# First attention of a fused layer kernel: values ahead of scores, half of a projection moved behind the scores, a bias added in place

## The edit

`v0` goes ahead of `s0` and the second half of the projection, `out 1`, behind both; the projection was between `q0` and `s0`. Because banks are taken in the order of the steps, `v0` and `s0` also exchange banks. GpSimd now adds `b_out` to the residual `xs` in place, after the third layernorm has read it (step `norm`, l == 2), instead of into `xb` (the memory of `p0`) after the last `down`. With `xb` gone, `s0` on VectorE no longer waits for the last projection add (`out_kept`).

```diff
-    s += b("out", 0) + a("q0") + a("ctx_split") + setup("quant_w", 1) + b("out", 1) + setup("qkv_split")
-    s += a("s0") + a("v0") + setup("quant_w", 2) + a("v1", 0, 0) + a("v1", 0, 1) + a("v1", 1, 0) + b("norm3")
+    s += b("out", 0) + a("q0") + a("ctx_split") + setup("quant_w", 1) + setup("qkv_split")
+    s += a("v0") + a("s0") + b("out", 1) + setup("quant_w", 2) + a("v1", 0, 0) + a("v1", 0, 1) + a("v1", 1, 0) + b("norm3")
...
-        xb = p0
...
-            def down(g, t):
-                if t == TILES - 1:
-                    pool.wait_ge(*kept_at(g, "down", (t,)))
-
-                    pool.wait_ge(out_kept.semaphore, out_kept.at(g - 1, 2))
-                    pool.tensor_tensor(xb[:, :, :], xs[:, :, :], repeated(bo[:, :], TILES), ALU.add)\
+            def norm(g, l):
+                if l == 2:
+                    pool.wait_ge(normed.semaphore, normed.at(g, 3))
+                    pool.tensor_tensor(xs[:, :, :], xs[:, :, :], repeated(bo[:, :], TILES), ALU.add)\
                         .then_inc(bias_done.semaphore, 1)
...
                 dve.wait_ge(mask0_loaded.semaphore, mask0_loaded.at(g, 2))
-                dve.wait_ge(out_kept.semaphore, out_kept.at(g - 1, 2))
                 dve.scalar_tensor_tensor(flat(p0[:, :, :]), src, D ** -0.5, flat(mask0_s[:, :, :]),
                                          ALU.mult, ALU.add).then_inc(done, 1)
...
                 dve.tensor_tensor(flat(x3[:, 2 * half:2 * half + 2, :]), hbank[:, half, 0:2 * D],
-                                  flat(xb[:, 2 * half:2 * half + 2, :]), ALU.add).then_inc(out_kept.semaphore, 1)
+                                  flat(xs[:, 2 * half:2 * half + 2, :]), ALU.add).then_inc(out_kept.semaphore, 1)
```

More of the change, by code:

```diff
@@ L460, in area_free @@
                 pool.wait_ge(w1_lo_done.semaphore, 1)
-            run({"qkv_split": qkv_split, "ffn_weights": ffn_weights, "consts": consts_wait, "down": down, "ctx_split": ctx_split,
+            run({"qkv_split": qkv_split, "ffn_weights": ffn_weights, "consts": consts_wait, "norm": norm, "ctx_split": ctx_split,
                  "turn3": turn3, "y": mix, "area_free": area_free}, pool)
```

## What the kernel has to compute

```python
x = x + attention0(layernorm(x), ctx, mask0)     # one head of 128; scores, softmax, values
x = x + ffn0(layernorm(x))                       # FP4 quantised gate / up / down
x = x + attention1(layernorm(x), ctx, mask1)     # 16 heads of 64; ... @ Wout.T + b_out
x = x + experts(layernorm(x))                    # 8 experts, all computed, gated by entmax

def attention0(x, ctx, mask):
    q, k, v = x @ Wq.T, ctx @ Wk.T, ctx @ Wv.T
    w = softmax(q @ k.T / sqrt(128) + mask)
    return w @ v
```

## Where the time went without the edit

| | before |
|---|---|
| median of 3 runs | 1897.03 us (1894.96 to 1897.38) |
| the profiled execution, its own time | 1895.33 us |
| its span in the profile | 1893.3 us |
| TensorE, matmul (PE) busy | 1822.8 us (96%) |
| TensorE, weight load (PEld) busy | 1595.4 us (84%) |
| VectorE (DVE) busy | 1401.7 us (74%) |
| ScalarE (ACT) busy | 1014.5 us (54%) |
| GpSimd (POOL) busy | 375.9 us (20%) |
| granted TensorE clock | 0.989 of full speed |

### One profiled run, no edit

How to read it: one execution, slowest core, us unless ns; L and a number is a source line. 1 busy time by engine, 2 the same in 40 slices (tenths; PEclk the granted TensorE clock), 3 DMA queues, 4 the chain that set the end, 5 groups by cost and what they waited for, 6 DMA issues and landing times. The chain is left out here.

```text
span 1893.3 us, 40617 instructions
## 1 busy us (share of the span) xinstructions
PE 1822.8 (96%) x16315; PEld 1595.4 (84%) x16315; DVE 1401.7 (74%) x4047; ACT 1014.5 (54%) x1833; POOL 375.9 (20%) x326
## 2 busy tenths in 40 slices
PE   5689999999999999999999999999999999999988
PEld 4579888888988889888888988889888888988877
DVE  7877687776877777787776877777787776877741
ACT  4354556546464554556546464554556556465533
POOL 2002111121212212111121212212111221212213
PEclk8799999999999999999999999999999999999989
DMA  5000000000000000000000000000000000000000
GB/s 192 1 16 1 7 17 2 22 1 15 8 2 22 2 22 1 7 17 2 22 1 18 6 1 22 2 22 1 7 16 2 22 1 19 5 2 7 1 7 6
DMA packets 33322, 25.97 MB, mean 14 GB/s; under 512 B 10416, under 2 KB 30192, under 8 KB 32880
## 3 DMA queue, kind: packets, MB, share of 16 engines
q1 hardware_dynamic: 33136, 23.38, 4.0%
HBM read 19.18 MB, written 4.19 MB: 12 GB/s over the span
## 5 line engine op out<-in xcount | busy, mean ns | idle before, releaser
L1108 PEld LDWEIGHTS ybank<-w2s,ht 128*128 128x128 f32 x4096 | 500.1, 191 | 26.8 <-issue 7.7
L1108 PE MATMUL ybank<-w2s,ht 128*128 128x128 f32 x4096 | 519.1, 276 | 0.0
L558 ACT ACTIVATE ht<-hbank,b1s 128x512 f32<-128x512 f32 x512 | 348.4, 687 | 312.3 <-PE hbank L899 306.6
L453 POOL TENSOR_TENSOR setup_area<-setup_area,gates 128x512 f32<-128x512 f32 x128 | 134.3, 1049 | 1192.0 <-DVE setup_area L883 1192.0
L897 PE MATMUL hbank<-x_hi,w_hi 128*128 128x512 f32 x512 | 228.9, 447 | 1.3
L468 ACT ACTIVATE p1t<-bank 64x512 f32<-64x512 f32 x256 | 151.6, 592 | 106.0 <-PE bank L1059 104.6
L898 PE MATMUL hbank<-x_lo,w_hi 128*128 128x512 f32 x512 | 202.7, 396 | 0.0
L899 PE MATMUL hbank<-x_hi,w_lo 128*128 128x512 f32 x512 | 201.8, 394 | 0.0
L780 DVE TENSOR_TENSOR s<-bank,mask_s 128x512 f32<-128x512 f32 x128 | 88.2, 689 | 126.0 <-PE bank L1050 77.4
L457 POOL TENSOR_TENSOR setup_area<-setup_area 128x512 f32<-128x512 f32 x128 | 171.1, 1336 | 10.0
L468 ACT ACTIVATE qt<-bank 128x512 f32<-128x512 f32 (+1 forms) x192 | 105.7, 559 | 96.7 <-PE bank L1001 61.0
(11 more groups left out here) (189 smaller groups left out, 3256.3 us busy)
## 6 DMA issues: line engine op xcount, KB each, us to landing
x_in<-in_x SPq DMA_DIRECT2D x16, 256.0 KB, 2.9
ct<-in_ctx_t SPq DMA_DIRECT2D x16, 256.0 KB, 3.2
out<-setup_area SPq DMA_DIRECT2D x16, 256.0 KB, 2.3
mask_s<-in_mask SPq DMA_DIRECT2D x32, 64.0 KB, 2.9
w2s<-in_w SPq DMA_DIRECT2D x1, 2048.0 KB, 10.8
setup_area<-in_w SPq DMA_DIRECT2D x1, 2048.0 KB, 9.1
mask_u<-in_mask SPq DMA_DIRECT2D x16, 64.0 KB, 3.2
v<-in_wkv_t SPq DMA_DIRECT2D x1, 512.0 KB, 4.2
```

Of the source, the lines that this page charges most:

```text
L453: pool.tensor_tensor(y, y, wide(gates[:, :, e], D), ALU.mult).then_inc(y_weighed.semaphore, 1)
L558: act.activation(ht[:, n % HT_SLOTS, :], hbank[:, n % 2, :], ACT.Relu, bias=b1s[:, n:n + 1])\
L1108: mm = pe.matmul(ybank[:, e % 2, tok(t)], ht[:, n % HT_SLOTS, tok(t)], w2s[:, n, :], start=(f == 0 and t == 0), stop=(f == FC - 1 and t == ...
```

## Forecast, written ahead of the run

TensorE, 96% busy, was taken to bound the kernel; 1897.0 less 12.5 us for the pt0 wait plus 1.6 us for q0t gave 1886.1, and a little for the restart made it 1885.5 us, between 1880 and 1892.

## Timing with the edit

Faster: a run takes 0.81% less time than it did.

The changed kernel takes 1881.16 us (median of 4 runs, 1879.63 to 1882.92), against 1897.2 us before (median of 4 runs, 1894.96 to 1897.73). The ratio is 0.9919, with a 95% interval of 0.9907 to 0.9932: 0.8% or 16.0 us faster. The profiled execution took 1882.92 us, with a span of 1880.9 us.

What follows compares the result with a forecast made beforehand.

Steps and rivals of the forecast that it cites:

- The main cause: Ahead of the transposes pt0: TensorE's wait for the bank of v0 goes away, 16 x 0.78 = 12.5 us saved.
- Both parts of the reordering are needed: Around pt0: v0 ahead of s0 frees the bank early; the later projection, about 3.7 us, runs during the softmax.
- The copy of q0t: Between v0 and s0: v0 fills about 0.9 us, perhaps 0.1 us a group stays open, 1.6 us given back.
- What a wait costs beyond its idle time: Restart behind each idle stretch on TensorE: gives back a little more, taking the sum of 1886.1 to 1885.5 us.
- The sum: Whole kernel: 1897.0 - 12.5 + 1.6 = 1886.1 us, forecast as 1885.5 us with the restart.
- The layernorm ahead of the experts (norm3): Ahead of turn3: the layernorm starts only 0.2 us later, xn would end at 1150.5, 0.6 us of slack left.
- the way to a slower kernel that the prediction named: turn3 waits about 1 us in 15 groups, s0 0.3 us for q0t: about 1904 us; slower given 0.05.
- The bias add: Moves to GpSimd's idle time and takes one wait from s0; counted as nothing.

## Afterwards

### Why the prediction held, and which of its terms were off

**The main cause.** The kernel is 16.0 us faster mainly because TensorE no longer waits, once in each of 16 groups, ahead of the transposes of the first attention's softmax (pt0). It had stood idle for 0.78 us each time, 12.5 us in all, and 0.3 us in all is left. The wait was for a PSUM bank: ScalarE freed it by copying the values product v0 out, and did that copy only behind the four exponentials. In the trace of before the copies begin at 1147.11, though v0 had been on TensorE from 1143.90 to 1144.96. With only ScalarE's two jobs exchanged, and every order on TensorE kept, the kernel took 1889.55 us against 1896.82 us, and the wait fell to 0.21 us, now for the exponentials.

The Trainium skill, page "PSUM — Partial Sum Buffer", section "Engine vs sequencer instructions", says that ScalarE's queue is strictly first in, first out. The trace agrees: a product that was complete at 1144.96 was copied at 1147.11 at the earliest, behind exponentials that stood ahead of it in ScalarE's order and had begun at 1145.55.

**Both parts of the reordering are needed, as the prediction had it.** It said that the values ahead of the scores free the bank and cover ScalarE's copy of the queries (q0t), which the scores need, and that the second half of the projection covers the softmax. Each part was also run alone, with the bias add already in place. With the values ahead but the projection in its old place the kernel took 1901.92 us, 5.1 us more than before, and TensorE waited 1.10 us a group for the exponentials. With the projection behind but the scores still first it took 1894.61 us, 2.2 us less than before, and the scores waited 0.69 us a group for q0t. The sum of the two parts alone would be a loss of 2.9 us; together they gain 16.0 us.

**The copy of q0t: charged 1.6 us, costs 0.9 us.** The prediction left 0.1 us open per group between the end of v0 and the start of the scores. The trace shows no wait of the scores there: the copy ended at 1134.51 and the scores began at 1134.60, 0.89 us behind v0. But their first weight load began only at 1134.56, right behind the copy, and the product behind the scores starts 0.96 us after them (1134.60 to 1135.56), where it was 0.89 us before (1143.01 to 1143.90). The stretch from the transposes that open the group (turn 0) to the first product of the second attention's values (v1) is 0.06 us a group longer than before, 0.9 us over 15 groups.

**What a wait costs beyond its idle time: put at about 0.6 us in all, is the term that was mis-sized.** The prediction took the displayed idle time of 0.78 us as the size of the wait, and allowed a little more for the restart behind it. From the first v1 product to pt0 the stretch became 0.92 us shorter, and from pt0 to the transposes behind norm3 (turn3) another 0.15 us: 1.07 us for 0.78 us of displayed idle time. That is 0.29 us a group, 4.6 us if it holds in all 16, where about 0.6 us was allowed.

The traces show where it lies. The first 0.15 us stand ahead of pt0. Displayed idle time begins at the modelled end of the last v1 matmul, 0.39 us after its start, but in the changed kernel pt0 starts 0.24 us behind that matmul (1141.00 to 1141.24). Before it started 1.17 us behind it (1146.66 to 1147.83), which is 0.93 us lost for 0.78 us displayed. With only ScalarE's jobs exchanged it was 0.60 us (1143.47 to 1144.07), 0.36 us lost for 0.21 us displayed: the same 0.15 us. The rest stands between pt0 and turn3: 4.11 us where TensorE did not wait, 4.26 us before, and 4.35 us with only ScalarE's jobs exchanged, where the wait was for the exponentials. So the cost on top was 0.3 us for the wait of 0.78 us and 0.4 us for that of 0.21 us. It was 0.4 us again for the wait of 1.10 us that came with the values ahead and the projection in its old place (1.47 us over the same two stretches). In these traces it comes once a wait and doesn't grow with it. The cause of the part behind pt0 was not isolated.

**The sum.** In the steady groups 1.07 us from the wait, less 0.06 us for q0t, and about 0.1 us in the rest of the group give the 1.11 us that a group is shorter. From the first turn3 to the fifteenth that is 15.5 us, nearly all of the measured 16.0 us. The prediction counted 16 waits of 0.78 us. What the two waits in the start of the kernel gave back can't be told apart, as the first turn3 of the two traces differs by 3.2 us the other way.

**The layernorm ahead of the experts (norm3): slack forecast 0.6 us, measured 0.48 us.** The worry was that the later projection would push this layernorm, which the prediction calls the third, beyond the transposes that need it. Its result was ready at 1144.64 and the weight load of those transposes began at 1145.12. No wait came, and the way to a slower kernel that the prediction named did not open.

**The bias add: counted as nothing, gives about 1 us, and makes the move possible.** With this part alone the kernel took 1896.06 us, a ratio of 0.9997 (0.9987 to 1.0006), so the times can't tell it from nothing. Its trace has groups of 113.44 us against 113.53 us. The timelines show how most of it comes about. Before, GpSimd's bias add ran at the beginning of the second attention's layernorm, and a small VectorE operation that met it was stretched:

```profile
1195.29 1.28 POOL L433 TENSOR_TENSOR p<-xs,bo 128x512 f32<-128x512 f32 x1 [0.19 <-DVE xs L767]
1196.15 0.44 DVE L659 TENSOR_TENSOR small<-stats 128x4 f32<-128x4 f32 x1
...
1199.24 1.11 DVE L681 TENSOR_SCALAR xn<-xs,small 128x128 f32<-128x128 f32 x4
1200.41 0.66 PE L933 MATMUL bank<-ident,xn 128*128 128x128 f32 x4
```

With the bias add in place alone, it runs behind the layernorm:

```profile
1196.26 0.17 DVE L656 TENSOR_TENSOR small<-stats 128x4 f32<-128x4 f32 x1
...
1199.09 1.11 DVE L678 TENSOR_SCALAR xn<-xs,small 128x128 f32<-128x128 f32 x4
...
1200.29 1.28 POOL L430 TENSOR_TENSOR xs<-xs,bo 128x512 f32<-128x512 f32 x1 [5.10 <-DVE xn L678]
...
1200.51 0.60 PE L929 MATMUL bank<-ident,xn 128*128 128x128 f32 x4
```

The same VectorE operation took 0.44 us before and 0.17 us with the add moved. Before, xn was ready at 1200.35 and TensorE started the transposes at 1200.41; with the add moved it was ready at 1200.20, 0.31 us ahead of them. The changed kernel shows the same 0.17 and 0.31 us. From the expert matmuls ahead of these transposes to the product behind them TensorE takes 2.21 us before (1198.61 to 1200.82) and 2.14 us with the add moved (1198.73 to 1200.87): 0.07 us a group, about 1 us over 15 groups. With only ScalarE's jobs exchanged and the add in its old place it is 2.21 us too.

The add in place also opens the way for the reordering. Before, VectorE could not write the scores until the last projection add had read the residual plus bias from the memory of the scores; with the projection behind the scores, that add comes later in VectorE's own order. This is read from the code, and no run leaves it out.

### What to carry to other kernels

When an engine waits for a buffer of a ring, look at what the engine that frees it does just before: the copy may be ready to run and stand behind unrelated work in that engine's order, and then exchanging two steps there can be free (here it gave 7.3 us, and the step that was put behind ended no later). Taking a wait away uncovers the next one behind it (here 0.21 us for the exponentials once the bank was free, and 0.69 us for the copy of q0t as soon as the scores moved up), so plan the filler for each of them before judging a reordering by one part. Price a wait of TensorE from start to start of the matmuls around it, and not by its displayed idle time: the waits ahead of these transposes cost 0.3 to 0.4 us more than was displayed, so that even the wait of 0.21 us was worth about 0.6 us a group.

### What the runs showed of the hardware that was not expected

A wait of TensorE costs more than its idle time in the profile, by an amount that is not in proportion to it: with 0.78 us of idle time removed, two stages became 1.07 us shorter, at a granted clock of 1.00. Where 0.21 us of idle time was left, the same two stages took 0.59 us more than without a wait (2.54 and 4.35 us against 2.19 and 4.11 us).

A VectorE operation on 128x4 elements took 0.44 us in place of 0.17 us when a GpSimd add was under way, and ended with it: GpSimd's add of 1.28 us began at 1195.29 and ended at 1196.57, the VectorE operation ended at 1196.59. In each of the 16 groups of that trace the two ends lie 0.02 us apart, and in each group of the run with only the bias add moved the operation takes 0.17 us. The Trainium skill, page "SBUF — State Buffer", section "Who interferes with whom", says that a VectorE tensor_tensor with both inputs in SBUF contends with GpSimd's reads, and that the port pair the two share is an exclusive lock. The trace agrees: the VectorE operation ended only when the GpSimd add had.
